# VectorE's items one step later, turning in runs of 32 columns, and projections at other steps

**Profile.** How to read it: one execution, slowest core, us unless ns; L and a number is a source line. 1 busy time by engine, 2 the same in 40 slices (tenths; PEclk the granted TensorE clock), 3 DMA queues, 4 the chain that set the end, 5 groups by cost and what they waited for, 6 DMA issues and landing times.

```text
span 1665.8 us, 25809 instructions
## 1 busy us (share of the span) xinstructions
PE 1493.3 (90%) x7664; PEld 1258.3 (76%) x7672; DVE 1062.4 (64%) x1872; ACT 579.6 (35%) x1293; POOL 831.1 (50%) x998
## 2 busy tenths in 40 slices
PE   7799698889999999999878989899999999898948
PEld 6556497678788787887767979788787879787836
DVE  7775886576676766667664565656556565656654
ACT  3564363433332333323223332333333332333311
POOL 4477262665555655554444644545453635544430
PEclk9899999999999999999988999999999999999979
DMA  4100252586666766767723554545545454544550
GB/s 145 45 1 1 92 180 84 175 268 208 224 216 221 249 207 221 232 202 231 249 74 112 180 190 142 189 151 172 158 143 189 157 189 139 183 157 160 156 165 26
DMA packets 200464, 269.87 MB, mean 162 GB/s; under 512 B 12594, under 2 KB 144050, under 8 KB 199890
## 3 DMA queue, kind: packets, MB, share of 16 engines
q1 hardware_dynamic: 200402, 269.12, 50.2%
HBM read 167.36 MB, written 101.71 MB: 162 GB/s over the span
## 4 chain that ended last, share of the span: by engine, by line
PE 51%; DVE 21%; issue 13%; ACT 6%; POOL 4%; DMA 2%; DVEq 0%; ACTq 0%; POOLq 0%; SPq 0%; another core or an unknown queue 0%
PE bank L829 11%; PE bank L721 11%; PE bank L722 10%; PE bank L723 10%; DVE PT L1034 7%; DVE negm L1021 3%; PE bank L1754 3%; DVE negm L1013 2%; PE bank L1781 2%; ACT PR L924 2%; POOL P L1395 1%; DMA PD<-moved 1%; ACT oTh L906 1%; PE bank L1643 1%; PE bank L1708 1%
## 5 line engine op out<-in xcount | busy, mean ns | idle before, releaser
L1137 POOL TENSOR_SCALAR PR<-PR,lrec 128x768 f32<-128x768 f32 x256 | 233.6, 913 | 475.3 <-DVE lrec L1026 474.9
L1034 DVE STREAM_TRANSPOSE PT<-PD 128x768 f32<-128x768 f32 x256 | 398.9, 1559 | 8.7 <-DMA PD<-moved 6.3
L829 PE MATMUL bank<-PT,V 128*128 128x256 f32 x1536 | 375.9, 397 | 29.0 <-issue 26.3
L829 PEld LDWEIGHTS bank<-PT,V 128*128 128x128 f32 x1536 | 296.7, 199 | 74.0 <-issue 33.6
L920 ACT ACTIVATE PR<-bank,nmx,qsc 128x768 f32<-128x768 f32 x128 | 127.0, 992 | 366.5 <-DVE nmx L1018 366.3
L924 ACT ACTIVATE PR<-bank,negm 128x768 f32<-128x768 f32 x128 | 115.6, 903 | 347.7 <-DVE negm L1021 322.9
L721 PE MATMUL bank<-KTh,qTh 128*128 128x512 f32 (+1 forms) x512 | 189.4, 370 | 15.5 <-ACT PR L924 6.6
L722 PE MATMUL bank<-KTl,qTh 128*128 128x512 f32 (+1 forms) x512 | 174.3, 340 | 0.0
L723 PE MATMUL bank<-KTh,qTl 128*128 128x512 f32 (+1 forms) x512 | 173.5, 339 | 0.0
L991 DVE TENSOR_TENSOR oTl<-bank,oTh 128x256 fp32r<-128x256 f32 x128 | 54.4, 425 | 183.4 <-ACT oTh L906 183.4
L721 PE MATMUL bank<-WOh,oTh 128*128 128x512 f32 x256 | 110.5, 432 | 37.3 <-DVE oTl L991 30.1
(11 more groups left out here) (250 smaller groups left out, 3107.1 us busy)
## 6 DMA issues: line engine op xcount, KB each, us to landing
moved<-PR SPq DMA_DIRECT2D x256, 384.0 KB, 2.9
PD<-moved SPq DMA_DIRECT2D x256, 384.0 KB, 3.6
WQraw<-in_wq SPq DMA_DIRECT2D x64, 256.0 KB, 3.7
WOraw<-in_wo SPq DMA_DIRECT2D x64, 256.0 KB, 4.0
WKVraw<-in_wkv SPq DMA_DIRECT2D x16, 512.0 KB, 4.2
GUraw<-in_gu SPq DMA_DIRECT2D x8, 896.0 KB, 4.8
WDraw<-in_wd SPq DMA_DIRECT2D x7, 512.0 KB, 3.3
C2raw<-in_ctx SPq DMA_DIRECT2D x1, 2048.0 KB, 11.5
```

Of the source, the lines that this page charges most:

```text
L829: ins = pe.matmul(m[:, 0:2 * P], V[:, base + k, :], PT[:, i % 2, k, :], start=(k == 0), stop=(k == KT6 - 1))
L1034: v.transpose(dst.rearrange("p k (j c) -> p c k j", c=4), PD[:, t % 4, :].rearrange("p (c k i) -> p c k i", c=4, i=32))\
L1137: pool.tensor_scalar(PR[:, t % 4, :], PR[:, t % 4, :], lrec[:, t % 4:t % 4 + 1], 1.0, ALU.mult, ALU.mult).then_inc(s.pn, 1)
```

**Timings so far.**

- median of 3 runs: 1663.6 us (1663.37 to 1666.21)
- profiled execution: 1667.62 us, span 1665.8 us
- mean granted TensorE clock: 0.956
- TensorE matmul busy: 1493.3 us (90%)
- VectorE busy: 1062.4 us (64%)
- GpSimd busy: 831.1 us (50%)
- ScalarE busy: 579.6 us (35%)

**Computes.**

```python
# layer 4: 32 heads of 128, 8 key/value heads, keys = 512 cached ones + 256 new ones, rotated
scores = einsum('bhld,bhtd->bhlt', rope(x @ wq.T), k_full) / sqrt(128)
out    = einsum('bhlt,bhtd->bhld', softmax(scores), v_full)
x      = x + out.reshape(b, l, 4096) @ wo.T
# layer 5: 32 heads of 128, 8 key/value heads, per batch 512 context keys + 256 own ones
q, k   = rms_norm(latents @ Wq), rms_norm(concat([context, latents]) @ Wk)
scores = einsum('bhgqd,bhkd->bhgqk', q, k) / sqrt(128)
out    = einsum('bhgqk,bhkd->bhgqd', softmax(scores), concat([context, latents]) @ Wv)
x      = x + out.reshape(b, l, 4096) @ Wo
```

**Change tried.** On VectorE the late items of step t are done in step t + 1, after that step's maximum (the early ones after them). The block turning writes its 32 columns of a block as one run, where before they stood 4 columns apart; the two evictions of pv read PSUM in the order that gives the tokens back. Projections get other steps, and loads and splits of weights move with them. In A5 a key turning waits for as many key scalings as it needs, where before it waited for the last, and the first two turnings stand at the end of step 14, where before they stood early in step 15.

```diff
-WO_STEPS = (4, 6, 8, 8)
+WO_STEPS = (5, 6, 6, 8)
...
-        late[(4 * h - 2) % NQT].append(("q", h, int(h == 0)))
+        late[q_steps[h]].append(("q", h, int(h == 0)))
     for c in range(n_ktr):
-
-        early[NQT - 1 if c < 2 else 0].append(("ktr", c, int(c < 2)))
+        if not normed:
+            early[NQT - 1].append(("ktr", c, 1))
+        elif c < 2:
+            late[NQT - 2].append(("ktr", c, 1))
+        else:
+            early[0].append(("ktr", c, 0))
...
-            late[(4 * h - 1) % NQT].append(("ssq", h, int(h == 0)))
+            late[q_steps[h] + 1].append(("ssq", h, int(h == 0)))
...
+            A.scalings = len(kv_steps) if normed else 1
+            A.scaled = [-(-(c + 1) * A.per_ktr // A.plan.per) if normed else 1 for c in range(n_ktr)]
...
         A4 = attention(0, False, OwnSems(sem, "a4", False), a["wq1"], a["wkv1"], a["wo1"],
-                       2, 6, 2, [11, 12], XTh, XTl, cols4, wk4)
+                       2, 6, 2, (14, 2, 4, 10), (9, 11), XTh, XTl, cols4, wk4)
...
         A5 = attention(NKV, True, OwnSems(sem, "a5", True), a["wq2"], a["wkv2"], a["wo2"],
-                       12, 12, 4, [7, 9, 10, 11, 12, 13], XCh, XCl, cols5, wk5)
+                       12, 12, 4, (12, 0, 4, 8), (7, 9, 10, 10, 11, 12), XCh, XCl, cols5, wk5)
...
+        def by_token(x, b):
+            return x[:, b * 256:(b + 1) * 256].rearrange("p (t j c) -> p t j c", t=2, c=4)
+        def turned_columns(m):
+            return m[:, 0:256].rearrange("p (t c j) -> p t j c", t=2, c=4)
...
-                    pe.wait_ge(s.k_sc, G + 1)
+                    pe.wait_ge(o.k_sc, A.scalings * (G - A.g0) + A.scaled[i])
...
-                    act.activation(oTh[h][:, b * 256:(b + 1) * 256], m[:, 0:256],
-                                   ACT.Copy).then_inc(s.o_hi, 1)
+                    act.activation(by_token(oTh[h], b), turned_columns(m), ACT.Copy).then_inc(s.o_hi, 1)
...
-                    v.tensor_tensor(oTl[h][:, b * 256:(b + 1) * 256], m[:, 0:256],
-                                    oTh[h][:, b * 256:(b + 1) * 256].bitcast(F32),
-                                    ALU.subtract).then_inc(s.o_lo, 1)
+                    v.tensor_tensor(by_token(oTl[h], b), turned_columns(m),
+                                    by_token(oTh[h], b).bitcast(F32), ALU.subtract)\
+                        .then_inc(s.o_lo, 1)
...
-                v.transpose(dst.rearrange("p k (j c) -> p c k j", c=4),
+                v.transpose(dst.rearrange("p k (c j) -> p c k j", c=4),
...
                     if own:
                         maxes(g, t)
+                    if t >= 1:
+                        for u in plan.late[t - 1]:
+                            item(kind, u, g)
+                    elif kind != "first":
+                        for u in plan.late[NQT - 1]:
+                            item("last" if kind == "epi" else "mid", u, g - 1)
                     for u in plan.early[t]:
                         item(kind, u, g)
                     if kind == "epi":
                         A.next_lo(v, t)
-                    for u in plan.late[t]:
-                        item(kind, u, g)
...
-                if j == A.n_kv - 1:
-                    ins.then_inc(s.k_sc, 1)
+                ins.then_inc(o.k_sc, 1)
...
-                    if t in (9, 10, 12, 13):
-                        split_wo(g, (9, 10, 12, 13).index(t))
-                    if t in (11, 14) and more:
-                        split_wq(g + 1, (11, 14).index(t))
-                    if A.normed and t in (8, 10, 11, 12, 13, 14) and more:
-                        rms_keys(g + 1, (8, 10, 11, 12, 13, 14).index(t))
+                    if t in (9, 10, 11, 13):
+                        split_wo(g, (9, 10, 11, 13).index(t))
+                    if t in (8, 12) and more:
+                        split_wq(g + 1, t // 4 - 2)
+                    if A.normed and more:
+                        for j in range(A.n_kv):
+                            if (9, 11, 12, 12, 13, 14)[j] == t:
+                                rms_keys(g + 1, j)
```

More of the change, by code:

```diff
@@ L97, in __init__ @@
         self.q_lo = sem("a_q_lo")
-        self.k_sc = sem("a_k_sc")
         self.v_copied = sem("a_v_copied")
@@ L119, in __init__ @@
         self.kt_lo = sem(f"{name}_kt_lo")
+        self.k_sc = sem(f"{name}_k_sc")
         if not normed:
@@ L136, with attention_plan @@
 VSTEP = 6
-WO_STEPS = (4, 6, 8, 8)
-def attention_plan(n_kv, n_ktr, kv_steps, normed):
+WO_STEPS = (5, 6, 6, 8)
+def attention_plan(n_kv, n_ktr, q_steps, kv_steps, normed):
     early = {s: [] for s in range(NQT)}
@@ L507, in build, with attention @@
         shared = AttentionSems(sem)
-        def attention(g0, normed, own, wq, wkv, wo, n_kv_tiles, n_tiles, n_ktr, kv_steps, xh, xl,
-                      q_cols, wcol):
+        def attention(g0, normed, own, wq, wkv, wo, n_kv_tiles, n_tiles, n_ktr, q_steps, kv_steps,
+                      xh, xl, q_cols, wcol):
             A = Attention()
@@ L513, in attention @@
             A.wq, A.wkv, A.wo = wq, wkv, wo
-            A.plan = attention_plan(n_kv_tiles, n_ktr, kv_steps, normed)
+            A.plan = attention_plan(n_kv_tiles, n_ktr, q_steps, kv_steps, normed)
             A.n_kv, A.n_tiles, A.n_ktr, A.per_ktr = len(kv_steps), n_tiles, n_ktr, n_tiles // n_ktr
             A.first_proj = n_tiles - n_kv_tiles
+            A.scalings = len(kv_steps) if normed else 1
+            A.scaled = [-(-(c + 1) * A.per_ktr // A.plan.per) if normed else 1 for c in range(n_ktr)]
             A.xh, A.xl, A.q_cols, A.wcol = xh, xl, q_cols, wcol
@@ L1041, in body @@
                     lagged(kind, turned, g, t)
+                    if kind == "pro":
+                        for u in plan.early[t] + plan.late[t]:
+                            item(kind, u, g)
+                        continue
                     if t == 0 and present(kind, -1):
@@ L1167, in body @@
                         q_scale(g, (t + 1) // 4)
+                    if t in (1, 5):
+                        split_wq(g, (t + 7) // 4)
                     if t == 2 and more:
                         split_wkv(g + 1)
-                    if t in (3, 7):
-                        split_wq(g, (t + 5) // 4)
                     if not A.normed and t == 4 and more:
                         rotated_keys(g + 1)
-                    if t in (9, 10, 12, 13):
-                        split_wo(g, (9, 10, 12, 13).index(t))
-                    if t in (11, 14) and more:
-                        split_wq(g + 1, (11, 14).index(t))
-                    if A.normed and t in (8, 10, 11, 12, 13, 14) and more:
-                        rms_keys(g + 1, (8, 10, 11, 12, 13, 14).index(t))
-                    if not A.normed and t == 13 and more:
+                    if t in (9, 10, 11, 13):
[6 more added lines that the diff above has]
+                                rms_keys(g + 1, j)
+                    if not A.normed and t == 14 and more:
                         scaled_keys(g + 1)
@@ L1266, in body @@
                         move_in(g - 1, NQT - 1)
-                    if t == 4 and more:
+                    if t == 2 and more:
                         load_wq(sp, A, g + 1, 0)
-                    if t == 8:
+                    if t == 6:
                         if more:
@@ L1273, in body @@
                             A.load_next(sp)
+                    if t == 8 and more:
+                        load_wq(sp, A, g + 1, 2)
                     if t == 9:
@@ L1277, in body @@
                         load_wo(sp, A, g, 3)
-                    if t == 11 and more:
-                        load_wq(sp, A, g + 1, 2)
             iterations(sp, A, body)
```

**Predicted.** It took TensorE, with its waits and the half clock after some, to bound the kernel. 1663.6 - 53 + 35 gave about 1645, less half clock 1632 us; 1600 to 1656 was to hold it 8 times in 10.

**Outcome.** Faster: a run takes 3.1% less time than it did.

The change made the kernel faster: 1613.7 us (1610.19 to 1615.92, 4 runs) against 1664.9 us (1663.37 to 1670.08, 4 runs), a ratio of 0.9685, 95% interval 0.9656 to 0.9714. That is 51 us.

The account below looks back on a forecast made before the run.

Parts of the forecast that it names:

- Its own terms: Whole kernel: 1663.6 - 53 + 35 is about 1645 us; less time at half clock then gives about 1632 us.
- 53 us of waits go, some 35 us of new ones come: TensorE: 30.1 us (output's low part) and 23.2 us (keys' scaling) go; bank waits in 8 groups per attention give 35 back.
- the one worked out at about 1.9 us: Second attention, third key and second output projection: bank freed after maximum, scaling, oTl (1.6 us), about 1.9 with small item, semaphores.
- About 1 us in each of 16 groups: TensorE's clock, both attentions: shorter waits leave about 1 us less at half clock per group, from about 1645 to 1632.
- The turning is VectorE's time, off the path, and buys slack only: VectorE's block turning: runs of 32 bring 1557 ns near 0.9 us, off the path, buying slack only.
- The finer scaling and the new steps take 53 us off the path: Key turnings wait only for needed scalings, first output projection moves a step from its needed block: 53 us off the path.
- The strongest way to the other side: More bank waits, 4 us per group more in second attention, 1 in first, clock still low: about 1685 us; slower 0.12.

**Why the prediction was right, and where it was wrong.**

The prediction was 1632 us; 1613.7 us was measured. Direction and range (1600 to 1656 us) held, the gain was 51 us instead of 32 to 33. The time came out near for a reason that was in part luck: what the prediction called off the path, the turning, brings 64 us by itself, and what it called the cause, the new steps, brings nothing by itself. Its own terms (1645 us and 16 us of clock) add up to about 1630 us.

The main cause of the measured outcome: before, TensorE stood still 13 times in the second attention for 2.9 to 3.3 us and 6 times in the first for about 2.1 us. It waited for an attention output's low part at the end of VectorE's queue, or for the keys' scaling at the end of GpSimd's, which starts its step only when VectorE has done a turning and a reciprocal sum. Behind all 13 and 4 of the 6 the clock went down to 1.2 GHz for a part of the next microseconds. After the change no wait of TensorE between 880 and 1520 us, in the second attention, is longer than 1.8 us, and from 960 to 1520 us the clock is below 1.00 in 2 of 140 stretches of 4 us, where it was in 25. Either of two parts of the change is enough for such a clock, with the same 2 of 140: the shorter turning (1601.1 us alone) or, on the new steps, the items behind the maximum (1616.4 us with the old turning). The profiled span fell by 55.2 us: 17.3 us are idle time, about 28 us the higher clock (mean 0.972 instead of 0.956, an estimate), and some 10 us of busy time stay unexplained.

**"53 us of waits go, some 35 us of new ones come": right in sum.** The two old waits, for the output's low part and the keys' scaling, fell from 53.3 to 2.6 us. The new bank waits came where they were forecast, and the one worked out at about 1.9 us (maximum, its scaling and an output's low part on VectorE before the bank is free) took 1.79 us. Bank waits rose from about 10 to 57 us instead of by 35, other idle time shrank, and the net was 17.3 us of idle time against 18 forecast, a sum that fits better than its parts.

**"About 1 us in each of 16 groups" for the clock: mis-sized.** This term carries about half of the forecast's error; the unexplained 10 us are the rest. It was read as a by-product of the waits, 16 us in all, and it measured about 28 us by the mean granted clock. The profile before had held it: a stretch of the second attention had a clock of 0.97 with two waits per group, and a wait of 3.30 us was followed by stretches of 4 us at 0.71 and 0.87. All 13 waits of that length there cost clock; of the 28 waits of 1.5 to 1.8 us for banks that came in their place, one did. The clearest witness is the kernel with the new placement and the later items but the old turning. In 550 us of the second attention it idles as much as the kernel before (busy 511.15 against 511.29 us), at a clock of 1.00 instead of 0.96, and its second attention as a whole is 15 us shorter.

**"The turning is VectorE's time, off the path, and buys slack only": wrong.** With the turning changed alone, nothing else, the kernel took 1601.1 us: more than the whole change brings. VectorE was busy 64% of the span, and from this it was read as having room. But it works its queue in order, and its idle time stood behind the turning: turning, maximum, a wait for ScalarE's exponential and eviction, then the low part for which TensorE waited. The turning went from 1560 to 970 ns, and the wait behind two of them from 2.91 to 1.69 us; the wait for the keys' scaling, behind GpSimd's work that starts after a turning, went from 3.30 to 2.38 us. When an addition into a spare tile was put ahead of each new turning, 0.45 us on average, the time was back at 1666.9 us, so the layout by itself is not the gain.

**"The finer scaling and the new steps take 53 us off the path": wrong as a cause.** The new steps and the finer key scaling alone left the time at 1664.4 us. The two waits did go, but waits of 48.6 us in all for the reading of a key turning came instead, up to 5.6 us long: VectorE's queue was as long as before, and TensorE met its end in another place. The new steps gave time only together with the items behind the maximum (1616.4 us); with the shorter turning they took 1613.0 us, 11.9 us more than the shorter turning without them.

So the parts don't add up. The turning alone brings 64 us; the new steps with the finer scaling alone nothing; the same with the items behind the maximum 49 us; all three 51 us. On the new steps either remedy for VectorE's queue suffices, and the second brings nothing more that these runs can tell (1613.0 and 1616.4 against 1613.7 us). The whole change is 12.6 us slower than the turning alone, with the second attention at 681.6 instead of 659.3 us and the first at 498.4 instead of 503.7. In it TensorE is idle 155.2 us instead of 138.1, and the waits for banks that VectorE frees only after the next maximum, 57 us in all, are new. They are not the only reason: with the items in their own step the new steps cost about as much (1613.0 us), by other waits, up to 4.6 us long, for a key turning. Whether items behind the maximum would gain on the old steps stays open: in the second attention they can't stand there, as the maximum would wait for an item behind it.

**The strongest way to the other side** (more places of bank waits, clock as low as before, 1685 us) did not come about: the bank waits came, but nearly all of them left the clock at 1.00.

**What to carry to other kernels.**

Idle time of an engine is slack only if the work that others wait for doesn't stand behind that idle time in the same queue; follow the queue backwards from the wait before calling an operation on it cheap. When the matmul engine waits, count what the clock loses afterwards as well: splitting a long wait into short ones can gain without any less waiting, as 39 us of idle time in 550 us did here at a clock of 1.00 instead of 0.96. And when several parts go into one change, run the plainest alone: here it was worth more than all together.

**What the runs showed of the hardware.**

**Turning.** A 32 x 32 block turning of 128 x 768 fp32 took 1560 ns (median) where neighbouring elements of a block were written 16 bytes apart, and 970 ns in runs of 32 elements. The Trainium skill, "SBUF — State Buffer", section "Door 1: The DMA port swizzle", says that consecutive accesses to one 16-byte line run at full bandwidth and that crossing to a new line costs; the trace agrees for VectorE's writes, 1560 against 970 ns.

**Strided reads of PSUM.** The two evictions that now read PSUM 128 bytes apart cost about the same as before: ScalarE's 374 and 383 ns, VectorE's 425 and 415 ns (medians before and after).

**VectorE beside GpSimd.** An addition of two 128 x 512 operands from SBUF took 0.68 us at the median, and 2.13 us while GpSimd ran a two-operand subtraction of 2.37 us; 50 of 256 such additions took more than 1 us. The Trainium skill, "GPSIMD Engine Reference", section "Specifications", says that the two engines share their SBUF interfaces and contend when VectorE has two SBUF inputs; this trace agrees. Of the turning, with one input, no such stretching is seen: 923 to 981 ns over all 256 of the kernel after.

**The clock.** Before the change all 13 waits of 2.9 to 3.3 us in the second attention were followed by a lower granted clock, and of six of 2.08 to 2.19 us in the first four were. After it one of 28 waits of 1.46 to 1.79 us in the second attention was: the one of 1.79 us before 1082.17, with 0.61 over 1084 to 1088, while the one of 1.79 us before 1261.53 left the clock at 1.00. In the first attention a wait of 2.08 us before 352.9 was followed by 0.65 over 352 to 356. In the kernel with the turning alone one wait of 2.38 us (before 1109.31) left the clock at 1.00, and another of 2.38 us (before 1195.32) was followed by 0.58:

```profile
1108.00:1112.00 4.00, 2.69 (x16) 2.47 (x17) 3.57 (x7) 2.02 (x4) 1.88 (x4) 1.00 0.37 137
...
1196.00:1200.00 4.00, 4.00 (x13) 3.25 (x12) 1.59 (x4) 1.93 (x4) 0.48 (x1) 0.58 0.61 182
```

What tells waits of one length apart is not shown by these runs.
